# A two-of-four feed-forward with its down product from half-precision pairs, its choice in bytes, and the first block prepared one body earlier

## The edit

- The selected hidden values, single precision before, are split into a half-precision value (`selected_high`, ACT) and a half-precision rest (`selected_low`, POOL; for the last unit DVE), and the down weights likewise, scaled by 64 (`down_weights_high`, `down_weights_low`). The down product is three half-precision products in place of one in single precision.
- The comparisons write bytes. The count of the two-of-four choice reads them two at a time as 16-bit integers.
- Gating, input, norm and the transposition of block 0 move from the second body of the drain into its first; the gate and up products of units 0 and 1 and the first comparison move up accordingly. Block 0 has its own copy of its gates and its own input buffer.
- In the last body of the drain the output gating (`gate_output`) is done by DVE in place of POOL.

The core of the diff:

```diff
+ONE_EACH = 257.0
 Y_SCALE = P ** 0.5 / (2.0 * W_SCALE * W_SCALE)
...
-        f_adj, f_part, f_keep = (yl[:, i].rearrange("p u s -> p (u s)").rearrange("p (i n) -> p i n", i=PLANES)
...
-        f_two = flat(yl[:, 5])[:, 0:512].rearrange("p (i n) -> p i n", i=2)
+        f_s = [o[:].rearrange("p t v d -> p (t v d)"), flat(osq[:])]
+        f_sp = [(flat(a1[:, 0]), flat(a_lo[:, 0])), (flat(a1[:, 1]), flat(a_lo[:, 1])),
+                (flat(standing[:, 0]), k16[:].rearrange("p a t s -> p (a t s)")),
+                (flat(standing[:, 1]), q16[:].rearrange("p a t s -> p (a t s)"))]
+        wd_flat = [w_[:].rearrange("p r u s -> p (r u s)") for w_ in (inv, invT)]
+        wd_parts = [w_.rearrange("p (f c) -> p f c", c=C) for w_ in wd_flat]
+        f_adj, f_keep = (flat(yl[:, i])[:, 0:512].bitcast(U8).rearrange("p (i n) -> p i n", i=PLANES) for i in (2, 4))
+        f_two = flat(yl[:, 5])[:, 0:256].bitcast(U8).rearrange("p (i n) -> p i n", i=2)
+        f_adj2, f_part2, f_keep2 = (flat(yl[:, i])[:, 0:512].bitcast(U16).rearrange("p (i n) -> p i n", i=PLANES)
+                                    for i in (2, 3, 4))
...
             def load_gates(dst, kind, half):
                 rows_ = gate_store[4 * half:4 * half + 4, kind * C:kind * C + C]
                 return sp.dma_start(dst[:, 4 * half:4 * half + 4], rows_.unsqueeze(0).broadcast_to([P, 4, C]))
+            sp.wait_ge(sig("knt_ps"), STEPS)
+            sp.dma_start(gates_0, gate_store[0:BG, 0:C].unsqueeze(0).broadcast_to([P, BG, C])).then_inc(sig("f_g0"), 16)
+            sp.wait_ge(sig("at"), STEPS)
+            sp.wait_ge(sig("pt"), STEPS)
+            load_inputs(0)
             sp.wait_ge(sig("vt_ps"), STEPS * 2)
...
                 pool.wait_ge(sig("f_hi"), j + 1)
                 gp.tensor_tensor(h16[:, 1, :, b, ts], h_f[:, j % 4], h16[:, 0, :, b, ts], ALU.subtract).then_inc(sig("f_lo"), 1)
+            def selected_low(u):
+                pool.wait_ge(sig("ah"), STEPS + u + 1)
+                gp.tensor_tensor(f_sp[u % 4][1], f_s[u % 2], f_sp[u % 4][0], ALU.subtract).then_inc(sig("al"), 1)
...
-                if s2:
+                if s1 and not s0:
                     for j in range(TL):
                         add_input(j)
-                if not s2:
-                    hidden_low(2)
-                    hidden_low(3)
-                output_scale(s3)
-                if s2:
-                    scaled_low(s2)
-                scaled_output(s3)
-                if s2:
                     for j in range(TL):
                         hidden_rstd(j)
                     hidden_low(0)
                     hidden_low(1)
+            def last_bodies(s0, s1, s2, s3):
+                if s2:
+                    gate_output(s3)
+                output_scale(s3)
+                scaled_output(s3)
+                if s2:
+                    scaled_low(s2)
+                    hidden_low(2)
+                    hidden_low(3)
                 if not s2:
                     add_input(TL)
...
                 if u >= 3:
                     add_residual(u - 3)
+                if u:
+                    selected_low(u - 1)
+                if u + 5 < NT:
+                    add_input(u + 5)
                 if 0 < u < NT - 3:
                     hidden_low(u + 3)
                 if u + 5 < NT:
-                    add_input(u + 5)
                     hidden_rstd(u + 5)
             for j in range(UNITS - 3, UNITS):
                 add_residual(j)
...
                     z_rows(0, s1)
+                    if not s0:
+                        turn_hidden(0)
+                        turn_hidden(1)
...
                     z_rows(1, s1)
+                    if not s0:
+                        turn_hidden(2)
+                        turn_hidden(3)
...
                 bk = bank[j % 2] if j >= NT - 4 else bank[0]
                 u = j // 2 * 2 + hh
-                need(pe, "f_s", u + 1)
+                pe.wait_ge(sig("al"), STEPS + u + 1)
                 if first:
-                    pe.wait_ge(sig("wd_dma"), 16)
+                    pe.wait_ge(sig("f_w_lo"), 10)
                     pe.wait_ge(sig("ya"), STEPS * 2)
                     need(pe, "yo_mul", j - 1 if j > NT - 4 else j)
-                s_ = f_s[u % 4].rearrange("p (i n) -> p i n", i=PLANES)
+                s_ = [half_.rearrange("p (i n) -> p i n", i=PLANES) for half_ in f_sp[u % 4]]
+                o_ = bk[:, (j % 2) * C:(j % 2) * C + C]
                 for p_ in range(PLANES):
-                    ins = m(bk[:, (j % 2) * C:(j % 2) * C + C], s_[:, p_, j % 2 * P:j % 2 * P + P], wd_sb[:, 2 * p_ + hh, :],
-                            start=(first and p_ == 0), stop=(last and p_ == PLANES - 1))
+                    for n_, (a, b) in enumerate(((0, 0), (0, 1), (1, 0))):
+                        ins = m(o_, s_[a][:, p_, j % 2 * P:j % 2 * P + P], wd_parts[b][:, 2 * p_ + hh, :],
+                                start=(first and p_ == 0 and n_ == 0), stop=(last and p_ == PLANES - 1 and n_ == 2))
                 if last:
                     ins.then_inc(sig("down_ps"), 1)
...
                 if not s2:
                     gate(1)
+                    up(1)
                 if s2:
                     refine(s2)
                     first_values(s2)
+                    gate(0)
                     key_state(s2)
                     first_output(s2)
-                    turn_hidden(0)
-                    turn_hidden(1)
                 bank_turn_output(0, s0, s3)
                 turn_output(0, s3)
                 if s2:
                     query_state(s2)
                     second_values(s2)
-                    turn_hidden(2)
-                    turn_hidden(3)
+                    up(0)
                 bank_turn_output(1, s0, s3)
                 turn_output(1, s3)
                 bank_output(0, s0)
                 project_output(0, s3)
                 if s2:
                     second_output(s2)
-                    gate(0)
                 bank_output(1, s0)
                 project_output(1, s3)
-                if s2:
-                    up(0)
             all_steps(pe, body, last_bodies)
-            up(1)
             for u in range(UNITS):
                 if 0 < u and u + 1 < UNITS:
...
                     qs_ = slice(q * 512, q * 512 + 512)
                     A(wu_flat[0][:, qs_], wu_raw[:, qs_], ACT.Copy, scale=W_SCALE).then_inc(sig("w_hi"), 1)
+            def down_weights_high(q):
+                act.wait_ge(sig("wd_dma"), 16)
+                act.wait_ge(sig("h_ps"), STEPS * 2)
+                act.wait_ge(sig("tm_ps"), STEPS * 2)
+                qs_ = slice(q * 1024, q * 1024 + 1024)
+                A(wd_flat[0][:, qs_], flat(ae[:, q]), ACT.Copy, scale=W_SCALE).then_inc(sig("w_hi"), 1)
+            def selected_high(u):
+                act.wait_ge(sig("f_s"), u + 1)
+                if u >= 2:
+                    need(act, "down_ps", (u // 2 - 1) * 2)
+                A(f_sp[u % 4][0], f_s[u % 2], ACT.Copy).then_inc(sig("ah"), 1)
             def hidden_turned(j):
                 b, g, ts = j // TL, j // CH, slice(j % TL * P, j % TL * P + P)
...
                 if s1:
                     z_tanh(0, s1)
+                    if not s0:
+                        hidden_turned(0)
+                        hidden_turned(1)
...
             def last_bodies(s0, s1, s2, s3):
-                if not s2:
-                    gate_silu(0)
-                if s2:
-                    up_weights_high(0, 2)
+                if s2:
+                    hidden_turned(2)
                     refined(s2)
-                    up_weights_high(2, 4)
+                    hidden_turned(3)
                     first_scaled(s2)
                     scaled_high(s2)
                     first_kept(s2)
+                    up_weights_high(0, 2)
                     first_output(s2)
-                    hidden_turned(0)
-                    hidden_turned(1)
+                    up_weights_high(2, 4)
+                if not s2:
+                    magnitude(0)
+                    down_weights_high(0)
+                    gate_silu(1)
+                    down_weights_high(1)
                 output_high(0, s3)
+                if s2:
+                    gate_silu(0)
                 if s2:
                     query_part(s2)
                 output_high(1, s3)
                 if s2:
                     second_kept(s2)
-                    hidden_turned(2)
-                    hidden_turned(3)
                     output_squares(s2)
             all_steps(act, body, last_bodies)
-            magnitude(0)
             for u in range(UNITS):
-                if u + 1 < UNITS:
+                if 0 < u and u + 1 < UNITS:
                     gate_silu(u + 1)
                 if 0 < u < NT - 3:
                     hidden_turned(u + 3)
                 if u + 1 < UNITS:
                     magnitude(u + 1)
+                selected_high(u)
         @block.vector
...
```

(165 more changed lines are left out.)

3 lines of the change are left out of this document (removed).

## The computation

```python
h = _layernorm(x, axis=-1) * (1 + ca) + sa
x = x + ga * _L0_attn_ref(h, W_qkv, W_z, W_b, W_a, conv_w, dt_bias, A_log, norm_w, W_out)
h = _layernorm(x, axis=-1) * (1 + cb) + sb
x = x + gb * _L0_ffn_ref(h, w_gate, w_up, w_down)

def _L0_ffn_ref(x, w_gate, w_up, w_down):
    h = silu(einsum('bsh,hi->bsi', x, w_gate)) * einsum('bsh,hi->bsi', x, w_up)
    h_sparse = _sparsify_2to4(h)  # in each group of 4 along i, the 2 largest |h| stay
    return einsum('bsi,ih->bsh', h_sparse, w_down)  # h: 8 x 256 x 1024
```

## Baseline

| | |
|---|---|
| median of three runs | 2005.51 us (2004.9 to 2010.05) |
| profiled execution, its own time | 2001.69 us |
| its span, first to last instruction | 2000.0 us |
| busy share PE, DVE, ACT, POOL | 97%, 90%, 87%, 69% |
| chain of waits, share of PE | 92% |
| POOL product of 128x1024 f32 (L510), mean of one | 2372 ns |
| granted TensorE clock, mean of the span | 0.990 |

### Profiler output for the unedited kernel

The page is one execution under the profiler, slowest core; times in us unless marked ns, Lnnn a source line. Parts: engine busy times, 40 slices in busy tenths (PEclk is TensorE's granted clock), DMA queues, the critical chain, the costliest instruction groups (busy, mean ns, idle before and its releaser), DMA issues.

```text
span 2000.0 us, 63702 instructions
## 1 busy us (share of the span) xinstructions
PE 1941.2 (97%) x24518; PEld 1653.2 (83%) x24518; DVE 1794.8 (90%) x2906; ACT 1742.2 (87%) x3591; POOL 1376.1 (69%) x958
## 2 busy tenths in 40 slices
PE   6699999999999999999999999999999999997899
PEld 5478888888888888888888888888888888886787
DVE  7789999999999999999999999999999999985897
ACT  7599999999999999999999999999999999896332
POOL 5467777777777777777777777777777777764452
PEclk9799999999999999999999999999999999998999
DMA  3000000000000000000000000000000000003000
GB/s 120 11 24 2 3 24 3 24 3 23 3 24 3 24 3 23 3 3 24 3 24 3 24 3 24 3 24 2 3 24 3 24 3 3 24 2 116 7 28 22
DMA packets 17741, 35.76 MB, mean 18 GB/s; under 512 B 5788, under 2 KB 14236, under 8 KB 15140
## 3 DMA queue, kind: packets, MB, share of 16 engines
q1 hardware_dynamic: 17444, 31.68, 4.6%
HBM read 29.04 MB, written 2.64 MB: 16 GB/s over the span
## 4 chain that ended last, share of the span: by engine, by line
PE 92%; DVE 3%; issue 2%; ACT 2%; POOL 1%; DMA 0%; SPq 0%; POOLq 0%; DVEq 0%; ACTq 0%
PE bank L650 81%; PE bank L653 10%; DVE cc L1846 1%; DMA osq<-in_x 0%; ACT yl L1302 0%; DVE yl L1914 0%; ACT y_acc L1287 0%; POOL go L538 0%; DVE b_le L1711 0%; POOL y_acc L561 0%; DVE cols L1805 0%; DVE oss L1953 0%; POOL osq L510 0%; POOL f_small L569 0%; DVE ae L1885 0%
## 5 line engine op out<-in xcount | busy, mean ns | idle before, releaser
L1846 DVE SCALAR_TENSOR_TENSOR cc<-bank,wc,cc 128x510 f32<-128x510 f32 (+2 forms) x768 | 558.8, 740 | 10.5 <-ACT cc L1337 0.8
L650 PE MATMUL bank<-h,w 128*128 128x512 f16 (+1 forms) x1920 | 419.7, 359 | 1.2 <-DVE zg L1959 0.9
L650 PEld LDWEIGHTS bank<-h,w 128*128 128x128 f16 x1920 | 173.7, 98 | 134.8 <-issue 2.5
L1422 ACT ACTIVATE inv<-bank 128x512 f16<-128x512 f32 x384 | 244.7, 637 | 15.9 <-PE bank L650 15.9
L482 POOL TENSOR_TENSOR rn<-n2m,mhalf 128x4 f32<-128x4 f32 x64 | 64.5, 1007 | 274.7 <-DVE n2m L1859 274.7
L1427 ACT ACTIVATE invT<-bank 128x512 f16<-128x512 f32 x384 | 246.5, 642 | 1.6 <-PE bank L650 1.6
L1914 DVE TENSOR_TENSOR yl<-bank,mask 128x512 f16<-128x512 f32 x320 | 218.9, 684 | 8.0 <-PE bank L650 7.9
L650 PE MATMUL bank<-inv,a 128*128 128x64 f16 (+1 forms) x3584 | 218.3, 197 | 3.0 <-ACT inv L1422 3.0
L1337 ACT ACTIVATE cc<-bank,wc 128x512 f32<-128x512 f32 x256 | 177.8, 695 | 30.1 <-PE bank L650 30.1
L650 PEld LDWEIGHTS bank<-inv,a 128*128 128x128 f16 x3584 | 180.9, 98 | 15.1 <-ACT inv L1422 4.1
L650 PE MATMUL bank<-w,goT 128*128 128x256 f16 x1536 | 190.6, 274 | 2.0 <-DVE goT L1966 2.0
(11 more groups left out here) (229 smaller groups left out, 5486.6 us busy)
## 6 DMA issues: line engine op xcount, KB each, us to landing
w_raw<-in_wh SPq DMA_DIRECT2D x15, 1032.0 KB, 4.7
v<-in_x SPq DMA_DIRECT2D x4, 512.0 KB, 4.1
out<-sol SPq DMA_DIRECT2D x16, 128.0 KB, 1.7
moving<-rank_store SPq DMA_DIRECT2D x64, 8.0 KB
standing<-rank_store SPq DMA_DIRECT2D x64, 8.0 KB
w_raw<-in_wgate SPq DMA_DIRECT2D x1, 1024.0 KB, 5.0
cc<-in_wup SPq DMA_DIRECT2D x1, 1024.0 KB, 4.7
pt<-gate_store SPq DMA_DIRECT2D x2, 512.0 KB, 4.1
```

Source lines behind the costliest of these rows:

```text
L650: return mm(o_, l_, r_, start=start, stop=stop, skip_group_check=True)
L1422: A(lefts(inv[:, ring(s)], l), halves(bL[0], l), ACT.Copy).then_inc(sig("x_ready"), 1)
L1846: V.scalar_tensor_tensor(dst, src, wc[:, par(s), i, 3 - j:4 - j], dst, ALU.mult, ALU.add).then_inc(sig(f"conv{i}"), 1)
```

## On the chip

New time over old: 1.0059, so slower.

| | before | after |
|---|---|---|
| median, 8 runs each | 2005.92 us (2003.53 to 2011.23) | 2019.28 us (2013.5 to 2021.65) |
| ratio to before, 95% interval | | 1.0059 (1.0047 to 1.007) |
| profiled execution, its own time | 2001.69 us | 2020.46 us |
| its span | 2000.0 us | 2018.7 us |

The kernel became slower by about 0.6%. Three stretches of the changed kernel; the columns are those of the earlier trace rows: busy us and instructions of each engine, granted clock, DMA.

What follows compares the result with a forecast made beforehand. The prediction took PE to set the loop's pace, DVE right behind, and DVE's wait for POOL's roots to hold the drain. Sum: 2005.5 - 6.5 (loop) - 9 (drain) + 1.5 (end) = 1991.5 us, range 1981 to 2000.

Steps and rivals of the forecast that it cites:

- PE's saving of 0.84 us in a unit: Feed-forward loop: the down product's 3.46 us of PE in single precision becomes 2.62 us, 0.84 us less per unit.
- The bytes take 0.6 us from DVE's count: Feed-forward loop: paired bytes halve the elements of DVE's count, about 0.6 us less, an estimate.
- DVE follows, for 0.5 us less in a unit: Feed-forward loop: 0.5 of PE's 0.84 us counted on per unit despite POOL's new pass, over 13 units: minus 6.5 us.
- the strongest way to the other side: POOL's pass holds DVE 0.5 us per unit beyond the bytes' gain, first drain body stalls: about 2012 us; slower, chance 0.05.
- The drain, minus 9 us: Drain: earlier preparation and filled PE waits give 10 us back, less 1 us for weight halves and longer first body.
- The end, plus 1.5 us: End: an ACT copy and a DVE subtraction follow the last choice before the last product, plus 1.5 us.
- That the bytes are slow to write: Loop, rival in the experiments: writing bytes makes the comparison slow, so it stays at 2.6 us; no chance given.
- That the drain made the kernel slower: Drain, rival in the experiments: the reordered drain made the kernel slower, about 2017 us with it alone; no chance given.
- That POOL's occupation alone costs the time: Loop, rival raised later: POOL's occupation costs the time whatever it does, about 2015 us or more; no chance given.

## Looking back

### Why the prediction was wrong

The main cause: a 128x1024 subtraction newly given to POOL (GpSimd) in every unit of the feed-forward loop holds up one DVE comparison, which then takes 2.60 us in place of 0.68. A unit of the loop takes 9.73 us, set by DVE, in place of 8.92 us, set by PE (8.70 us and 0.22 us of transpositions). With POOL writing zeros in place of the subtraction the kernel took 1995.55 us against 2019.28 us. The prediction was 1991.5 us, in a range of 1981 to 2000.

- **PE's saving of 0.84 us in a unit** was right. Eight single-precision products became 24 half-precision ones; where nothing else held it, with zeros for the low half, PE went from unit to unit in 8.08 us without a gap, and 8.92 - 0.84 is 8.08.
- **The bytes take 0.6 us from DVE's count** was right in size: the count ran 1.19 us from its first instruction to the next norm (1946.06 to 1947.25), and before it took 1.73 us in a unit that POOL left alone (1864.54 to 1866.27), 0.54 us more. In a unit where it met two passes of POOL it had taken 2.71 us (1948.08 to 1950.79). In the changed kernel both passes are over before the count begins (1945.46 against 1946.06).
- **DVE follows, for 0.5 us less in a unit** is the step that failed first of all. The prediction had seen a 256-element comparison at 0.41 and at 0.95 us and read it as meeting POOL, rightly, and then let a new pass of 2.3 us cost about as much as one of those meetings. A meeting isn't a fixed fee: DVE waited until POOL had ended, so it costs what is left of the other's instruction, 1.92 us here. Without it DVE would have needed 9.73 - 1.92 = 7.8 us in a unit (an estimate), and PE 8.1. Against the DVE unit of 8.91 us before, from starts: 1.93 us more in the comparison, 0.41 us more in the normalisation, which now meets POOL's addition of the input, and 1.52 us less in the count, of which the bytes are 0.54. That is the 0.82 us more. With the subtraction the loop took 12.6 us more in place of the 6.5 us less that were forecast: 19 us of the miss.
- As the strongest way to the other side the prediction named a POOL pass that holds DVE for 0.5 us per unit more than the bytes free, together with a first drain body that stalls on the norm's roots, at 2012 us. The way through the pass was right and its price too small: 0.82 us in a full unit. The first body did stall, but not on the roots.
- **The drain, minus 9 us**, is the second step that failed, for 10.6 us of the miss: with the reordered drain alone the kernel took 2001.88 against 2005.01 us, minus 3.1 us. The waits for the norm's roots in the second body did go (4.79 us before the first normalisation), but DVE stood 5.53 us there for the high halves of the up weights that ACT makes. And the preparation went in front of work on the critical path in the first: the four gatings ran while POOL ran its own passes, 5.10 us where the same four took 2.49 us in the old place, the low halves of the gate weights took 2.34 us behind them, and PE stood 4.16 us for the masked rows that DVE made after both. The first body grew by 7.2 us, the second shrank by 3.5 us, and what follows up to the comparison of unit 1 by 5.3 us: minus 1.6 us in the traces. With the down product from pairs, whose weights have to be split there, it took 3.2 us more (unit 1 is compared 76.63 us after the drain's start against 73.42 us), where 1 us was set for that and the longer first body together. In the changed kernel the drain was 1.6 us longer, not 9 us shorter.
- **The end, plus 1.5 us**, was right: 8.61 against 7.27 us.

The Trainium skill's page "SBUF — State Buffer", section "Who interferes with whom", says that a DVE instruction with two inputs in SBUF contends with a GpSimd instruction that reads SBUF, "not with one that only writes it". Its section "Summary: rules for kernel authors" says that the one that issues second "fully blocks until the first finishes". The traces agree: the comparison took 2.60 us beside a subtraction that began 0.24 us earlier and 0.68 us beside a fill of 0.94 us. The section "Who interferes with whom" also counts `tensor_scalar` among the operations that can contend with GpSimd, since it can enter a two-port mode when its operands allow it. Here one took 0.40 us in the kernel before and 1.23 us beside two of three fills, which fits; which mode it ran in no trace shows.

That the bytes are slow to write was ruled out by 0.68 us with bytes written. That the drain made the kernel slower was ruled out by the kernel with the new loop and the drain of before: 2019.72 us. That POOL's occupation alone costs the time holds in part: with three fills of zeros in a row, 3.0 us of POOL where the subtraction took 2.3, the comparison stayed at 0.68 us and the kernel took 2005.66 us, 10 us more than with one fill (1995.55 us) and 13.6 us less than with the subtraction. In a unit of 9.04 us against 8.07 the normalisation took 0.31 us more and two counts that now met POOL's later passes 0.66 us; DVE had no gap in either. Moving the pass to DVE gave 2016.04 us only: the pass costs 1.13 us there in a unit, and the comparison took 1.21 us, since POOL's addition of the inputs moved up and met it.

### What to carry to other kernels

Work given to POOL, which was busy for only 10.23 of 20 us, wasn't free, since it held up the engine that had no slack. Where two engines are seen to hold one another up, price a new pass by its own length, less what of it falls beside instructions that keep their length, as DVE's product with an operand in PSUM did here. Before DVE's or POOL's order is changed, look at one period of both timelines side by side, for an instruction whose length differs from unit to unit: it marks the meetings, and a shift by a microsecond makes new ones. A stage with gaps takes new work only if it stands behind, not ahead of, what the next engine waits for.

### What the runs showed of the hardware that was not expected

- The hold works both ways. POOL's addition on 128x1 elements took 1.09 us (1938.23 to 1939.32) beside DVE's selection with two operands in SBUF (1938.07 to 1939.28), and 0.19 us elsewhere in the same kernel. It ended 0.04 us after the selection.
- DVE's product with one operand in PSUM (two instructions, 1.27 us from 1944.86 us) kept its length beside a POOL subtraction (0.71 us from 1944.75 us); it took 1.27 us in the kernel before too, and 1.26 us beside a fill.
- In the kernel with three fills DVE's normalisation has a recorded start 0.08 us before the end of the first fill and 0.14 us ahead of the second (1942.35 against 1942.43 and 1942.49), and yet ended 0.14 us after the second (1943.58 and 1943.44). So a recorded start that comes first didn't mean that it went first. Recorded times of POOL are rough, and one kernel shows it.
- 16-bit integer counts over pairs of bytes ran 0.41 us for 256, 0.28 us for 128 and 0.42 us for 512 elements; the same work in half precision on twice the elements took 0.68, 0.28 and 0.69 us when POOL left it alone.
